# A decoder of two layers on one core: the table that interleaves its two streams is laid out anew

## The edit

Only the four lists of turns differ, and the number of pieces by which the first stream is ahead on SP (131 becomes 135).

```diff
 ORDER = {
-    "sp": (131, "x9 y1 x1 y1 x1 y2 x16 y1 x6 y1 x38"),
-    "pe": (74, "y1 x1 y9 x1 y6 x1 y2 x1 y6 x1 y4 x1 y7 x1 y4 x1 y2 x1 y1 x3 y5 x1 y2 x3 y2 x1 y1 x1 y1 x4 y3 x1 y1 "
-        "x3 y1 x1 y1 x3 y1 x3 y1 x2 y1 x2 y2 x1 y2 x1 y5 x1 y1 x4 y6 x1 y6 x1 y1 x8 y1 x3 y1 x2 y1 x3"),
-    "act": (94, "y1 x4 y1 x9 y1 x2 y3 x2 y2 x1 y2 x1 y2 x1 y1 x1 y3 x1 y3 x1 y1 x1 y1 x2 y2 x1 y1 x3 y3 x3 y2 x1 y4 "
-        "x3 y2 x2 y2 x1 y11 x1 y1 x4 y2 x9 y1 x3 y2 x1 y3 x1 y2 x1 y3 x1 y1 x1 y1 x2 y1 x1 y1 x1 y4 x1 y1 x3 "
-        "y1 x12 y1"),
-    "v": (133, "y1 x8 y1 x3 y1 x1 y1 x2 y2 x1 y2 x1 y1 x2 y1 x25 y1 x5 y1 x14 y1 x5 y4 x1 y2 x2 y1 x1 y1 x2 y1 x15 "
-        "y1 x13 y1 x2 y1 x2 y1 x1 y5 x1 y1 x1 y2 x3 y2 x4 y1 x1 y1 x1 y1 x6 y1"),
+    "sp": (135, "x7 y4 x19 y1 x3 y1 x42"),
+    "pe": (74, "y1 x1 y10 x1 y5 x1 y2 x1 y6 x1 y4 x1 y7 x1 y3 x1 y3 x1 y1 x3 y5 x1 y2 x3 y1 x1 y1 x1 y2 x4 y3 x1 y1 "
+        "x2 y1 x1 y1 x4 y1 x3 y1 x2 y1 x2 y1 x1 y3 x1 y5 x1 y1 x4 y6 x1 y6 x1 y1 x9 y1 x2 y1 x2 y1 x3"),
+    "act": (94, "y1 x4 y1 x9 y1 x2 y3 x2 y2 x1 y2 x1 y2 x1 y1 x1 y3 x1 y3 x1 y1 x1 y1 x2 y1 x1 y2 x1 y1 x3 y2 x2 y1 "
+        "x1 y3 x2 y1 x1 y3 x2 y2 x1 y11 x7 y2 x3 y1 x4 y1 x3 y2 x1 y3 x1 y2 x1 y3 x1 y1 x1 y1 x2 y1 x1 y3 x1 "
+        "y3 x1 y1 x15 y1"),
+    "v": (133, "y1 x8 y1 x3 y2 x2 y2 x2 y1 x2 y2 x1 y1 x25 y1 x5 y1 x13 y1 x6 y4 x2 y2 x2 y2 x2 y1 x4 y1 x24 y1 x2 "
+        "y1 x2 y1 x1 y5 x1 y1 x1 y2 x3 y1 x2 y2 x3 y1 x1 y1 x3 y1 x3"),
 }
```

## What the kernel has to compute

```python
# layer 0: a state space block, sparse latent attention, a quantised feed-forward
dt = softplus(dt @ W_dt + b_dt)
h = exp(dt_t[..., None] * A) * h + dt_t[..., None] * B_t[:, None, :] * x_t[..., None]   # step by step over 256 tokens
y_t = sum(h * C_t[:, None, :], -1)
...
# latent attention: each query takes 64 chosen keys, with repeats; 16 heads of 16
# feed-forward: bitlinear(x, w1), gelu, layernorm, bitlinear(., w2)
# layer 1: self-attention (16 heads of 16), cross-attention (16 heads of 64), 8 experts of which 6 are taken
return _glu_mlp(x, wg, wu, wd)
```

## The kernel as it stood

| | |
|---|---|
| Median of three runs | 3932.6 us |
| The profiled execution: its time, its span | 3932.63 us, 3930.8 us |
| Granted TensorE clock, mean | 0.924 |
| PE, DVE, ACT, POOL busy | 83%, 72%, 51%, 20% of the span |
| Chain that ended last | PE 51%, DVE 25%, ACT 11%, issue 5%, POOL 3%, SPq 3%, DMA 2% |

### One profiled run, no edit

How to read it: one execution, slowest core, us unless ns; L and a number is a source line. 1 busy time by engine, 2 the same in 40 slices (tenths; PEclk the granted TensorE clock), 3 DMA queues, 4 the chain that set the end, 5 groups by cost and what they waited for, 6 DMA issues and landing times.

```text
span 3930.8 us, 58912 instructions
## 1 busy us (share of the span) xinstructions
PE 3268.8 (83%) x22402; PEld 2239.9 (57%) x22402; DVE 2816.5 (72%) x5072; ACT 2015.3 (51%) x4658; POOL 799.3 (20%) x644
## 2 busy tenths in 40 slices
PE   2558989798898989889788998979889898988877
PEld 1335656566565655656556565655656565565555
DVE  5687687867778686777868778776877868677622
ACT  2346455554645546455554645555464555645432
POOL 1313050310405022040401305031040502204000
PEclk8779999998999989999998999989999899999987
DMA  5112141413314131241313214041321413123110
GB/s 196 62 59 90 47 132 44 140 55 104 104 46 132 44 125 70 73 135 46 113 63 111 84 52 152 20 142 52 112 96 46 132 44 130 65 83 119 46 41 17
DMA packets 205692, 336.50 MB, mean 86 GB/s; under 512 B 23968, under 2 KB 175008, under 8 KB 190688
## 3 DMA queue, kind: packets, MB, share of 16 engines
q1 hardware_dynamic: 205408, 332.72, 24.7%
HBM read 311.66 MB, written 20.97 MB: 85 GB/s over the span
## 4 chain that ended last, share of the span: by engine, by line
PE 51%; DVE 25%; ACT 11%; issue 5%; POOL 3%; SPq 3%; DMA 2%; DVEq 0%; POOLq 0%; ACTq 0%
PE ps L869 8%; DVE region_x L1483 6%; PE ps L638 5%; PE ps L930 4%; PE ps L619 4%; PE ps L815 3%; PE ps L796 3%; POOL region_x L1262 3%; DVE region_x L1463 3%; SPq L330 2%; PE ps L784 2%; PE ps L650 2%; DVE nm L1504 2%; ACT ps L1041 2%; PE ps L829 2%
## 5 line engine op out<-in xcount | busy, mean ns | idle before, releaser
L1262 POOL TENSOR_TENSOR region_x<-region_x 128x512 f32<-128x512 f32 x512 | 645.3, 1275 | 218.5 <-DVE region_x L1483 217.9
L1254 POOL TENSOR_TENSOR region_x<-region_x 128x512 f32<-128x512 f32 x128 | 162.9, 1272 | 2585.8 <-DMA rows_of_dt<-region_x 2506.0
L1041 ACT ACTIVATE ps<-region_x,aneg 128x255 f32<-128x255 f32 x1024 | 444.5, 473 | 407.0 <-DVE region_x L1483 312.5
L1483 DVE TENSOR_TENSOR_SCAN region_x<-ps,region_x 128x512 f32<-128x512 f32 x512 | 614.4, 1213 | 28.4 <-ACT ps L1041 26.6
L1504 DVE TENSOR_REDUCE nm<-ps 128x4 f32<-128x1024 f32 x256 | 306.7, 1218 | 43.5 <-PE ps L619 38.7
L869 PE MATMUL ps<-xTy,wide 128*128 128x256 f32 x1280 | 334.2, 420 | 0.0
L1347 DVE TENSOR_TENSOR xh<-ps,xh 128x512 f32<-128x512 f32 x80 | 55.2, 690 | 368.3 <-PE ps L930 162.2
L1605 DVE TENSOR_REDUCE rmax<-ps 128x4 f32<-128x1024 f32 x128 | 153.7, 1222 | 203.0 <-PE ps L796 201.6
L869 PEld LDWEIGHTS ps<-xTy,wide 128*128 128x128 f32 x1280 | 264.5, 212 | 50.1 <-issue 7.0
L1168 ACT ACTIVATE region_y<-ps,rmax 128x256 f32<-128x256 f32 x512 | 234.9, 482 | 64.9 <-DVE rmax L1605 64.9
L619 PE MATMUL ps<-region_y 64*128 64x256 f32 x1024 | 171.8, 475 | 114.6 <-DVE VP L1590 52.4
(11 more groups left out here) (247 smaller groups left out, 6642.7 us busy)
## 6 DMA issues: line engine op xcount, KB each, us to landing
region_x<-rows_of_dt SPq DMA_DIRECT2D x1024, 128.0 KB, 2.9
wide<-in_wgate SPq DMA_DIRECT2D x16, 1280.0 KB, 5.3
wide<-in_wup SPq DMA_DIRECT2D x16, 1280.0 KB, 8.1
down<-in_wmoe SPq DMA_DIRECT2D x16, 1280.0 KB, 5.6
wide<-in_wq SPq DMA_DIRECT2D x16, 1024.0 KB, 4.9
wide<-in_wk SPq DMA_DIRECT2D x16, 1024.0 KB, 7.8
wide<-in_wv SPq DMA_DIRECT2D x16, 1024.0 KB, 10.0
down<-in_wo SPq DMA_DIRECT2D x16, 1024.0 KB, 8.5
```

The lines of the kernel that those rows point to most:

```text
L1041: last = f(ps[:, 1 + 2 * (k % 2), half * T + 1:(half + 1) * T], dt_rep[k % SLOTS][:, 1:T], ACT.Exp, scale=aneg[:, k, half:half + 1])
L1262: nc.gpsimd.tensor_tensor(hbuf[k % HSLOTS], hbuf[k % HSLOTS], csb, ALU.mult).then_inc(hc_ready, 1)
L1483: nc.vector.tensor_tensor_scan(flat(hbuf[k % HSLOTS]), ps[:, 1 + 2 * (k % 2), :], flat(hbuf[k % HSLOTS]), 0.0, ALU.mult, ALU.add).then_inc ...
```

## Timing with the edit

The edit hardly moved the run time (-0.31%).

The changed kernel takes 3920.95 us (median of 8 runs, 3919.37 to 3922.34), beside 3932.84 us of the kernel before (8 runs, 3928.22 to 3937.36): a ratio of 0.9969, 95% interval 0.9958 to 0.998, or 11.9 us less. The spread shrinks as well, from 9 us to 3 us.

The account below looks back on a forecast made before the run. No single engine was taken to bound a whole sequence: VectorE is full during the scans, TensorE after them. Some 0.6 us a sequence, 16 times, gave 3932.6 - 9 = 3924 us, 8 times in 10 between 3896 and 3950 us.

Parts of the forecast that it names:

- The place: Start of one stream's scans, 1900 to 1920 us: TensorE busy 11.4 of 20 us; what the change can touch is mainly here.
- 0.6 us in each of 16 sequences: Scans' start: VectorE's 0.28 us wait gone, about half of 0.69 us from an earlier maximum; 16 x 0.6 = 9 us gained.
- The step on SP: SP queue: 1 MB load of `down` (L418) goes behind 19 pieces instead of 16, three row spreads (L330) ahead of it.
- The rows of unit 7: GpSimd's row product, which waited 6.3 us: same load and spreads still ahead, so its data was expected at the same moment.
- The way to slower: SP: `down` issued three issues later, unit 7's rows 1.9 us later, 16 x 1.9 = 30 us, 3963 us; slower by over 0.2%: 0.26.
- The other moves: Loads of `wide` behind that of xT and a few ScalarE turns: should cancel within some us.
- The change removes and adds no instruction: Whole kernel: most turns only move by one or two pieces, so mainly the scans' start is touched.

## Looking back

### Why the prediction was right in its time, and wrong in its sum

- **The time.** 3924 us was forecast, 3920.95 us measured; forecast a gain of 9 us, measured 11.9 us. That the two are so close is luck, as the gain is made of other parts than the forecast one (below). The sum itself was also a little off: 16 times 0.6 us is 9.6 us, not 9.
- **The place.** The prediction put the gain at the start of the scans of the state space block, where TensorE waits and the transfers crowd. That was right for most of it: with only the turns of TensorE and VectorE at this start put back, the changed kernel takes 3930.87 us instead of 3920.95, and with them in place but the old order of transfers it takes 3920.83 us.
- **The main cause.** A sequence is here the time from one V projection of self-attention to the next. In the kernel before, three of the traced sequences took 2.7 to 4.1 us longer than the regular 232.1 us. There the rows of dt times x for units 6 and 7 of the scans came late, behind a load of 1 MB; VectorE and GpSimd waited for them (1.77 and 7.58 us in one of these), TensorE stood for 2.46 us and then, ahead of its first sum over states (L563), for 0.79 us, and was granted 0.50 of its clock, 1.2 GHz, in the 6.8 us from the end of the first wait, where a regular sequence had 1.00. The low clock seems to be the larger part of the cost: in the trace of the changed kernel with the turns at the scans' start put back, two sequences with waits of 2.56 and 2.62 us at this sum took 235.3 us with a clock of 0.50 behind the wait and 233.0 us with 1.00, and two with waits of 2.08 and 2.04 us took 235.1 us with 0.53 and 232.3 us with 1.00. No run held the clock fixed. The changed kernel puts one pair of heads of self-attention more ahead of the state sum on TensorE, and the maxima for it earlier on VectorE. GpSimd's product of unit 7 starts no sooner than before (13.3 us after the V projection on the mean of sequences 1 to 14, before 13.1 us; at worst 15.1 us), but TensorE's wait at the state sum is 1.33 us at most, and no sequence is long. Over the first fourteen sequences that is 11.0 of the 12.3 us between the spans. In the kernel before, moving the load of 1 MB behind the rows, with nothing else changed, takes the long sequences away too: 3923.2 us instead of 3933.67.
- **The step that failed: 0.6 us in each of 16 sequences.** The prediction summed VectorE's wait of 0.28 us for the rows of unit 6, and half of a product of 0.69 us behind which a maximum stood, over all sequences. But a regular sequence takes 232.1 us before and after. Both terms were read from a regular sequence, and a regular sequence gives such bits back: in one of the kernel before, the turning of the maxima (L625) came 0.9 us late and the sequence was 0.2 us longer; with the load moved, GpSimd's product of unit 7 came 2 to 5 us sooner, and the sequence was not shorter at all. What ends a regular sequence at 232.1 us wasn't tried. The gain is 3 sequences times some 3.5 us, not 16 times 0.6.
- **The step on SP,** the load of 1 MB behind three more transfers of rows. It was forecast that the rows of unit 6 come earlier and those of unit 7 at the same moment. Both held. But it is worth nothing within the change (3920.83 us with SP's old list). With SP's new list alone the kernel takes 3937.09 us, beside 3933.67 us of the kernel before: VectorE no longer waits for unit 6, but four sequences are long by way of GpSimd and unit 7.
- **The rows of unit 7.** The prediction saw GpSimd's wait of 6.3 us for them and passed over it, as it would not change. What changes is how much of it reaches TensorE: 4.41 us at worst with SP's new list alone, 1.33 us at worst in the changed kernel.
- **The way to slower,** that the rows of unit 7 come 1.9 us later in every sequence (3963 us): they didn't; the mean start of GpSimd's product moved by 0.2 us.
- **The other moves** were to cancel. In the last sequence, 218.9 us instead of 222.1, they don't. With the turns at the scans' start put back, this sequence still takes 218.8 us, so the gain belongs to the later turns; with the 1 MB load moved alone it takes 221.8 us. It comes in steps: VectorE's last three products of the experts' part (L1664) start 2.6, 2.2 and 3.5 us earlier than before, the last at 195.6 us after the V projection instead of 199.1. Ahead of that last one, the product at L1660 now stands in front of the end of the feed-forward (L1569) instead of behind it, at 190.6 us instead of 198.3. Which of the later turns gives how much wasn't tried.
- **"The change removes and adds no instruction"** doesn't hold for ScalarE. The kernel puts in a load of an activation table wherever its order goes from one set of functions to another, and the new order does so more often: 127 loads (L957) instead of 97, of 1.28 us each. ScalarE was busy for 2048.8 us instead of 2015.3, and the kernel got faster all the same.

On the clock, the Trainium skill ("TensorE: Matmul & The Clock Gate", section "HAM oscillation — how this bites in real kernels") tells of a kernel where a wait for data lets the clock fall back, so that the work behind it starts cold; the long sequences agree, with 0.50 granted right after the wait. Not every wait did this: behind one of 2.62 us the granted clock stayed at 1.00. On the transfers, the Trainium skill ("DMA: Bandwidth & Descriptors", section "Queues, rings and completion order") says that each DMA engine takes the descriptors of a ring in their order; the traces agree: rows issued behind the 1 MB load kept GpSimd waiting 7.58 us in the long sequence, rows issued ahead of it 0.54 us.

### What to carry to other kernels

Lay the lengths of all repetitions side by side before pricing a change from one of them: here the typical one held no gain at all, and three odd ones held most of it. A wide spread between runs went with such odd ones: 47 runs of the kernel before lie between 3923.66 and 3950.57 us, and the fastest of them is as fast as the kernel with the load moved (3923.2 us), which has no long sequence. That its quickest runs had few of them is likely, but only one run was traced. Keep a bulk load out of the issue order just ahead of small transfers that somebody waits for, or else give the engine at the end of the chain independent work ahead of the step that can be late; each was worth some 10 us here (3933.67 to 3923.2 us with the load moved alone; 3930.87 to 3920.95 us with the turns at the start of the scans). And tables of turns for several engines are one thing: of one that gains 0.3%, VectorE's list cost 0.5% on its own and those of TensorE and ScalarE together 1.0%.

### What was not expected of the hardware

The rows of one unit (128 KB), issued behind the load of 1 MB, which went out 3.3 to 4.4 us after the V projection, let GpSimd start between 11.3 and 15.8 us after it in one execution of the kernel before; that spread of 4.5 us, and not the mean, made the time. A late row cost more than the wait for it: in a long sequence of the kernel before, TensorE's turning of the maxima (L625) came 4.3 us late, with 3.3 us of waits on TensorE, 0.7 us of which a regular sequence has as well, and 1.2 GHz instead of 2.4 for the 6.8 us from the first of them. And the same wait of TensorE did not always bring the clock down: waits of 2.56 and 2.62 us in one trace were followed by a granted clock of 0.50 and of 1.00, waits of 2.08 and 2.04 us by 0.53 and 1.00.
